# Attention parts of q and k laid out in DRAM by halves of the heads, with twelve half-size writes for six and the first batch handled half by half

## The diff under test

The DRAM tensor gets one more leading index, the half of the heads, and the columns of `w_qkv` are ordered on the host so that each half of the heads is a block of 64 partitions of `part`. Each write then moves 64 partitions and not 128, so there are twelve for each batch and not six, with the same bytes; the count of writes that have landed is kept for each half. The loads have the same sizes as before. For batches 0 and 1 SyncE now writes the first half, waits for it to land, loads it, and only then writes, waits for and loads the second. Later batches write all, q before k. Whoever reuses `part` waits for both halves' writes.

```diff
-    rows_dram = nc.dram_tensor("qk_rows", [2, 2, PARTS, PARTS, D, H, S], BF16, kind="Internal").ap()
+    rows_dram = nc.dram_tensor("qk_rows", [2, 2, 2, PARTS, PARTS, D, HALF, S], BF16, kind="Internal").ap()
...
-    parts_out = sem("parts_out")
+    parts_out = [sem(f"parts_out{half}") for half in range(2)]
...
-        def parts_to_dram(b, c):
-            for qk in range(2):
-
-                sp.wait_ge(parts_done, 2 * b + qk + 1)
-                by_copy = rows_dram[c, qk].rearrange("n m d h s -> m (d h) n s" if qk == 0 else "m n d h s -> m (d h) n s")
-                for copy in range(PARTS):
-                    sp.dma_start(by_copy[copy], part[qk][:, :, :]).then_inc(parts_out, 16)
+        def parts_to_dram(b, c, qk, half):
+
+            sp.wait_ge(parts_done, 2 * b + qk + 1)
+            by_copy = rows_dram[c, qk, half].rearrange("n m d h s -> m (d h) n s" if qk == 0 else "m n d h s -> m (d h) n s")
+            for copy in range(PARTS):
+                sp.dma_start(by_copy[copy], part[qk][half * P // 2:(half + 1) * P // 2, :, :]).then_inc(parts_out[half], 16)
 
         def stack_load(b, c, half):
 
-            sp.wait_ge(parts_out, 32 * PARTS * (b + 1))
+            sp.wait_ge(parts_out[half], 32 * PARTS * (b + 1))
...
-                src = rows_dram[c, qk].rearrange("n m d h s -> (n m d) h s")
+                src = rows_dram[c, qk, half].rearrange("n m d h s -> (n m d) h s")
...
-                    hs = slice(half * HALF + parity * HP, half * HALF + (parity + 1) * HP)
+                    hs = slice(parity * HP, (parity + 1) * HP)
...
         for b in (0, 1):
-            parts_to_dram(b, b)
-            sp.wait_ge(tails_set, 2 * b + 2)
-            stack_load(b, b, 0)
-            stack_load(b, b, 1)
+            for half in range(2):
+                for qk in range(2):
+                    parts_to_dram(b, b, qk, half)
+                sp.wait_ge(tails_set, 2 * b + 2)
+                stack_load(b, b, half)
         rows(0, 0, 0)
...
             if b < BATCH - 2:
-                parts_to_dram(b + 2, c)
+                for qk in range(2):
+                    for half in range(2):
+                        parts_to_dram(b + 2, c, qk, half)
...
-            pool.wait_ge(parts_out, 32 * PARTS * b)
+            for half in range(2):
+                pool.wait_ge(parts_out[half], 32 * PARTS * b)
...
                 if b == 1:
-                    act.wait_ge(parts_out, 32 * PARTS)
+                    for half in range(2):
+                        act.wait_ge(parts_out[half], 32 * PARTS)
                 e_part1(qk, n + qk, spare_bank)
                 e_whole(b, qk, n + qk, spare_bank)
```

More of the change, by code:

```diff
@@ L1493 @@
     by_parity = np.arange(H).reshape(2, HP, 2).swapaxes(1, 2).reshape(H)
-    arrays["L0_attn_w_qkv"] = np.concatenate([w_qkv[:, 0:2][:, :, by_parity].swapaxes(2, 3).reshape(E, 2 * E),
+    arrays["L0_attn_w_qkv"] = np.concatenate([w_qkv[:, 0:2][:, :, by_parity].reshape(E, 2, 2, HALF, D).swapaxes(3, 4).reshape(E, 2 * E),
                                               w_qkv[:, 2].reshape(E, E)], axis=1)
```

## The computation

```
qkv = einsum('bse,ef->bsf', x, w_qkv).reshape(b, s, 3, H, D)
scores = einsum('bhsd,bhtd->bhst', q, k) / sqrt(D)
attn = softmax(scores, axis=-1)
out = einsum('bhst,bhtd->bhsd', attn, v)
x = layernorm(x + out_projected)
x = layernorm(x + ffn(x))
```

## Where the time went without the edit

| | |
|---|---|
| median of three runs | 1053.09 us |
| the profiled execution, its time and its span | 1053.93 us, 1052.1 us |
| granted TensorE clock, mean | 0.986 |
| TensorE busy over the span, and from 120 to 180 us | 92%, 59.60 of 60 us |
| VectorE busy over the span | 80% |
| ScalarE busy over the span | 67% |
| GpSimd busy over the span | 29% |
| the DMA queue that SyncE feeds, share of 16 engines | 37.2% |
| first score tile on TensorE | 33.05 us after the start |

### Profiler output for the unedited kernel

How to read it: one execution, slowest core, us unless ns; L and a number is a source line. 1 busy time by engine, 2 the same in 40 slices (tenths; PEclk the granted TensorE clock), 3 DMA queues, 4 the chain that set the end, 5 groups by cost and what they waited for, 6 DMA issues and landing times. The chain is left out here.

```text
span 1052.1 us, 18672 instructions
## 1 busy us (share of the span) xinstructions
PE 968.3 (92%) x6840; PEld 365.3 (35%) x6840; DVE 846.5 (80%) x1828; ACT 707.3 (67%) x1374; POOL 307.9 (29%) x314
## 2 busy tenths in 40 slices
PE   3799999999999999999999999999999886399994
PEld 1122323223233323222233323232222454377773
DVE  3799999989898999989898989989985679512176
ACT  2047878777877878787777878777778652044446
POOL 4102122130304132130303132130001004876588
PEclk9999999999999999999999999999999999799997
DMA  4822535436252535436252535435000544222255
GB/s 139 223 61 93 112 117 132 116 88 155 94 112 93 112 114 135 119 86 153 95 112 92 113 114 132 116 91 140 9 13 1 178 133 170 76 41 29 36 145 160
DMA packets 103211, 111.72 MB, mean 106 GB/s; under 512 B 14160, under 2 KB 88144, under 8 KB 103120
## 3 DMA queue, kind: packets, MB, share of 16 engines
q1 hardware_dynamic: 98128, 103.64, 37.2%
q0 software_dynamic: 4992, 6.90, 3.5%
HBM read 57.61 MB, written 52.10 MB: 104 GB/s over the span
## 5 line engine op out<-in xcount | busy, mean ns | idle before, releaser
L645 DVE TENSOR_REDUCE neg_max<-max_ps 128x1 f32<-128x512 f32 x1024 | 653.0, 678 | 81.7 <-PE max_ps L409 79.3
L534 ACT ACTIVATE probs<-ring_ps 128x512 f32<-128x512 f32 x1024 | 542.0, 601 | 153.8 <-PE ring_ps L427 153.6
L409 PE MATMUL max_ps<-k_main,q_main 64*128 64x512 bf16 x1024 | 381.3, 393 | 13.8 <-DMA k_tail<-qk_rows 7.1
L427 PE MATMUL ring_ps<-q_tail,k_tail 64*128 64x512 bf16 x1024 | 319.8, 379 | 1.5 <-DMA q_tail<-max_part 1.5
L417 PE MATMUL ring_ps<-q_main,k_main 64*128 64x512 bf16 x1024 | 311.0, 381 | 1.5 <-ACT probs L534 0.9
L438 PE MATMUL pv_ps<-probs,v_ones 128*32 128x512 f32 x2048 | 272.7, 605 | 0.8 <-ACT probs L534 0.8
L417 PEld LDWEIGHTS ring_ps<-q_main,k_main 64*128 64x128 bf16 x1024 | 70.0, 94 | 270.5 <-ACT probs L534 224.1
L409 PEld LDWEIGHTS max_ps<-k_main,q_main 64*128 64x128 bf16 x1024 | 95.7, 94 | 144.2 <-DVE neg_max L645 94.8
L299 POOL CAST part<-whole 128x512 bf16<-128x512 f32 x28 | 17.0, 608 | 389.4 <-ACT whole L546 389.4
L427 PEld LDWEIGHTS ring_ps<-q_tail,k_tail 64*128 64x128 bf16 x1024 | 95.0, 95 | 16.8 <-DMA q_tail<-max_part 2.5
L438 PEld LDWEIGHTS pv_ps<-probs,v_ones 128*32 128x32 f32 x2048 | 40.3, 108 | 79.7 <-ACT probs L534 46.4
(11 more groups left out here) (174 smaller groups left out, 846.4 us busy)
## 6 DMA issues: line engine op xcount, KB each, us to landing
qk_rows<-part SPq DMA_DIRECT2D x96, 384.0 KB, 3.3
q_main<-qk_rows SPq DMA_DIRECT2D x64, 256.0 KB
k_main<-qk_rows SPq DMA_DIRECT2D x64, 256.0 KB
x_rows<-z SPq DMA_DIRECT2D x16, 272.0 KB, 3.3
xT<-in_xT POOLq DMA_DIRECT2D x16, 256.0 KB, 3.1
z<-in_L_attn_x SPq DMA_DIRECT2D x16, 256.0 KB, 7.4
sum_rows<-z SPq DMA_DIRECT2D x16, 256.0 KB, 3.5
z<-sum_rows SPq DMA_DIRECT2D x16, 256.0 KB, 5.0
```

The costliest lines, as they stand in the source:

```text
L409: nc.tensor.matmul(max_ps[:, n % BANKS, :], q_main[c][rows, pair, t * P:(t + 1) * P], k_main[c][rows, pair, :], start=True, stop=True).the ...
L427: nc.tensor.matmul(exp_bank(b, n), k_tail[c][rows_of(j % 2), 2 * g + j // 2, t * P:(t + 1) * P], q_tail[c][rows_of(j % 2), 2 * g + j // 2, ...
L534: nc.scalar.activation(probs[u % 2][:, j, :], exp_bank(b, n), ACT.Exp, scale=SCALE).then_inc(exp_done, 1)
L645: nc.vector.tensor_reduce(neg_max[pair // HP][:, parity_of(slot), pair % HP, t:t + 1], max_ps[:, n % BANKS, :], AX.X, ALU.max, negate=True ...
```

## On the chip

Change in run time: +0.92%.

The changed kernel took 1064.13 us, the median of five runs (1062.16 to 1067.22), against 1054.92 us for the kernel before in five runs (1052.52 to 1057.12): a ratio of 1.0092, 95% interval 1.0063 to 1.012. It is slower by some 9 us. The profiled run took 1063.01 us.

A forecast was written before the change was run, and what follows sets the result against it. The prediction took TensorE as the bound, waiting for the first stacks until 33 us and then busy nearly always. It summed 1053.1 + 1.4 (first score tile) + 0.5 (rows of maxima) to about 1055.0 us, range 1053.0 to 1058.2.

The forecast's parts named there:

- two terms: At the start: first score tile 1.4 us later, and 0.5 us added for the first rows of maxima.
- a shift passes on one to one: After the first 33 us TensorE is busy nearly always, so a first-tile shift reaches the end in full.
- the later batches' twelve issues lie off the path: In batches after the first two, the twelve write issues each were taken to add no time.
- the first half goes sooner: At the start, first half's writes land at 19.6 us, its loads near 29 against 33.05: 4 us sooner.
- its slow case: Writes from 64 partitions run at the loads' rate, about 210 GB/s, and the kernel takes 1058 us.
- a wait for both halves: Second half's writes land near 31.2, delaying ScalarE's copy and product of k; first score tile near 34.4, 1.4 us later.
- SyncE gets through the second batch near 58 to 60: Second batch moves about 8 us back, ending about when first rows of maxima are due (58.46); 0.5 us added.
- the strongest way to the other side: Second half's writes overtake the loads, land near 28; first tile near 31.2, 1.9 us earlier, for 1051.2 us.

## Review

### Why the prediction was wrong

The prediction said 1055.0 us in a range of 1053.0 to 1058.2, 1.9 us above the kernel before; the change cost some 9 us (1064.13 against 1054.92, a ratio between 1.0063 and 1.012). A loss was forecast, but not its size: two terms were too small. The first score tile came 4.76 us later and not 1.4, and the wait for the first rows of maxima added 4.2 us and not 0.5.

The main cause is the new order at the start, in which SyncE writes, waits for and loads one half of the heads and only then the other, together with writes from one block of 64 partitions, which run at about 190 GB/s where writes from all 128 ran at about 340. Either alone costs less than half. (A score tile is a product of q and k; the rows of maxima are six small transfers that SyncE issues behind the first two batches' loads, and without them TensorE can't make the first tile for the exponential.) This is when the first score tile and the first product with the rows of maxima started, and the median times (the kernel before took 1054.92 us in the runs of the changed kernel and 1054.41 us in the other two):

| writes | order | first tile | product with rows | time |
|---|---|---|---|---|
| full size, all 128 partitions | all, then loads | 33.05 | 63.47 | 1054.92 and 1054.41 |
| half size, blocks of 64 | all, then loads | 33.56 | 63.92 | 1055.08 |
| half size, even and odd partitions | half by half | 34.05 | 66.96 | 1058.32 |
| half size, blocks of 64 | half by half | 37.81 | 72.44 | 1064.13 |

At the product with rows the order costs 3.49 us, the slow block 0.45 us, and both together 8.97 us. Both single figures hold the twelve half-size writes too; half-size writes at the full rate in the old order were not run. That both together cost more than the sum agrees with SyncE's list: half by half it waits out four landings in the first two batches, and each is a slow one (its loads start at 22.29, 34.68, 49.65 and 61.91 us); with the fast writes they start at 20.21, 30.91, 44.50 and 56.94, and in the old order it waits only twice.

- **That TensorE is nearly always busy after the start, so that a shift passes on one to one, and that the later batches' twelve issues lie off the path.** Right. From 75 to 800 us TensorE was busy for 717.37 us before and 718.01 after, though the DMA engines' share rose from 0.41 to 0.47. The start had lost 8.97 us, the last exponential of the attention 8.7 and the span 9.1. The margin is small, though: with the half-size writes from blocks in the old order TensorE waited 1.1 us for later rows of maxima at 206.7 us.
- **That the first half goes sooner, with its writes landed at 19.6 us.** Wrong, and this is the term from which most of the rest follows. The sum took 340 GB/s, the rate of writes from 128 partitions, for writes from 64. They ran at 190 and landed at 22.29, nearly when all the bytes had landed before (22.75). The prediction had named a slow rate only as its slow case, at 1058, and this too fell some 6 us short. With the halves on even and odd partitions the rate was about 340 GB/s in most slices, and they landed at 20.21. The Trainium skill, "SBUF — State Buffer", section on the DMA port swizzle, says that bandwidth goes with how many of 16 ports the partitions reach, that partitions 0 to 63 reach eight, and gives 196 and 328 GB/s at 1 MiB for 64 and 128 partitions; this trace agrees with 190 and 340. By its formula the even partitions reach all sixteen, and the run with them agrees too.
- **That the same start also holds a wait for both halves: ScalarE's copy for the second batch waits for the second half's writes, TensorE's product of k for the copy, and the first score tile for the product.** The chain was right, to the step: the copy came at 34.68, the product at 35.81, the tile at 37.81. Only its start was off, 34.68 for 31.2, so that the tile was 4.76 us late and not 1.4; with the writes from even and odd partitions the copy came at 30.92 and the tile at 34.05, where the prediction had 31.2 and 34.4. With part buffers of its own for the second batch the first tile started at 31.70 and not at 37.81, which shows that this wait, and not the stack, held it. The stack's loads took 9.4 us in that run (22.33 to 31.70), just the 9.4 us that the prediction's 19.6 and 29 imply.
- **That SyncE gets through the second batch near 58 to 60, for which 0.5 us is added.** Wrong in size, and at either rate. It got there at 66.03 with slow writes and at 61.11 with fast ones, since the second batch is written and loaded half by half too, and pays the wait for landing twice. The rows had been ready at 63.22 and at 59.45. They were issued 2.8 us late, and the product that needs them came 2.7 us after their last issue where it had been 1.2, 1.4 us more, behind the loads issued just ahead of them. Together that is 4.2 us, the difference of the two waits (4.98 and 0.79). With the rows issued ahead of the last loads the wait was 0.79 us again and the product came at 68.63 and not at 72.44. With the early first tile (31.70) the rows were ready at 57.07 and issued at 63.28, and the product still came at 69.67, so the first tile gained 6.11 us and the kernel's start only 2.77.
- **That the strongest way to the other side was an early landing of the second half, for 1051.2 us.** It did not come: even with fast writes the second half had landed at 30.92.

What stays open: the runs with the rows moved ahead and with the buffers of their own took 1061.84 and 1061.35 us, 7.4 and 6.9 us above the kernel before, where their starts show 5.2 and 6.2. Their intervals hold these values. In the first of the two 3 us of the profiled run were lost in the expert stage, at a granted clock of 0.90 for 1.00 between 800 and 850 us. Its five runs had mean clocks from 0.978 to 0.987, and so had the runs of the kernel before, so the edit is not needed for it; its cause is not shown.

### What to carry to other kernels

Before a transfer is halved by partitions, find the rate of a transfer from one block of 64 in the trace, as here a block ran at 190 GB/s for 340, so that half of the bytes took nearly as long as all; every second partition kept the rate. When one queue does write, wait and load piece by piece, list everything that stands behind in it and everything that waits for the last piece: here the first piece's stack came 1.35 us sooner at best, and two such followers, a buffer's release and a small urgent transfer, set the time. A first tile that starts sooner is worth only what the next thing due lets through.

### What the runs showed of the hardware

- Writes of 192 KB from partitions 0 to 63 ran at about 190 GB/s, and the same writes from every second partition at about 340 GB/s in most slices (303 in the mean, with the gaps), with the same bytes going to the same places in DRAM.
- Twelve writes in one queue, three from the lower block, three from the upper, and so on, hardly added up: from 15.4 to 24.5 us, where only they ran, they moved 1.96 MB at 216 GB/s, against 190 for one block alone. Only for under 1 us at a change of block (18.7 to 19.2 us, for one) was the rate over 300 GB/s. The Trainium skill, "SBUF — State Buffer", section "Can I just issue two DMAs to hit both halves?", says that two concurrent transfers to the two blocks serialize, at 6% over a single one; this run agrees in the main, with 14%.
- Issuing a write of half the size was no cheaper: the first six took SyncE 4.91 us from the block and 4.04 us from the even partitions, where six of full size took 5.04 us. Over a whole run the median issue took 489 ns at full size, and 656 and 622 ns at half size, from the blocks and from even and odd partitions (760 from the blocks in the old order). So at the full rate the issue of half-size writes was the limit, at 292 GB/s.
